# Layer 2's lower products one step later, and the second weights split by ScalarE and VectorE

## The edit

The lower product (`hid_lo` by `w2hi`) moves into a function of its own, `lower_results`, which TensorE runs for step `g - 1` at the end of step `g`, after the hidden values of step `g + 2`. `c_done` is still counted there. VectorE's subtraction gets a wait for the lower product two steps back, whose buffer it overwrites. GpSimd no longer works in this stage: ScalarE copies each chunk of `w2e` to `w2hi`, VectorE subtracts to get `w2lo`; for the first expert all eight chunks come ahead of the steps, for the others one chunk in each of eight steps.

```diff
         @block.gpsimd
         def _(pool):
-            def split(expert):
-                pool.wait_ge(w2_in, 16 * expert + 16)
-                for c in range(HC):
-                    if not is_first(expert):
-
-                        pool.wait_ge(c_done, STEPS * expert - HC + c + 1)
-                    nc.gpsimd.tensor_tensor(w2hi[:, c, :], w2e[:, c * D:(c + 1) * D], keep["ones"][:, 0:1].to_broadcast([P, D]), ALU.mult).then_inc(w2hi_ready, 1)
-                    pool.wait_ge(w2hi_ready, HC * expert + c + 1)
-                    nc.gpsimd.tensor_tensor(w2lo[:, c, :], w2e[:, c * D:(c + 1) * D], w2hi[:, c, :].bitcast(F32), ALU.subtract).then_inc(w2lo_ready, 1)
-
-            split(0)
-            with pool.Fori(1, E) as expert:
-                split(expert)
+            pass
...
                                          start=c == 0 and i % 2 == 0 and wpart is w2hi, stop=False)
+
+            def lower_results(ep, g):
+                c, place = g % HC, g // HC
                 pe.wait_ge(lo_ready, 2 * STEPS * ep + g + 1)
...
                         hidden(ep + 1, g + 2 - 2 * STEPS)
+                    if g:
+                        lower_results(ep, g - 1)
+                    elif not is_first(ep):
+                        lower_results(ep - 1, 2 * STEPS - 1)
 
             over_experts(pe, body)
+            lower_results(E // 2 - 1, 2 * STEPS - 1)
...
+        def chunk_of_weights(ep, g):
+
+            par, at = g // STEPS, g % STEPS
+            if at < 2 and not (is_first(ep) and par == 0):
+                return 2 * ep + par, HC - 2 + at
+            if at >= HC + 2 and not (isinstance(ep, int) and 2 * ep + par == E - 1):
+                return 2 * ep + par + 1, at - HC - 2
+            return None
+
         @block.scalar
         def _(act):
+            def upper_weights(expert, c):
+                act.wait_ge(w2_in, 16 * expert + 16)
+                if not is_first(expert):
+                    act.wait_ge(c_done, STEPS * expert - HC + c + 1)
+                nc.scalar.copy(w2hi[:, c, :], w2e[:, c * D:(c + 1) * D]).then_inc(w2hi_ready, 1)
+
+            for c in range(HC):
+                upper_weights(0, c)
+
...
                     nc.scalar.activation(hid_hi[:, g % 2, :], bank[g % 2][:], ACT.Gelu_apprx_tanh).then_inc(hi_ready, 1)
+                    chunk = chunk_of_weights(ep, g)
+                    if chunk:
+                        upper_weights(*chunk)
...
+            def lower_weights(expert, c):
+                dve.wait_ge(w2hi_ready, HC * expert + c + 1)
+                nc.vector.tensor_tensor(w2lo[:, c, :], w2e[:, c * D:(c + 1) * D], w2hi[:, c, :].bitcast(F32), ALU.subtract).then_inc(w2lo_ready, 1)
+
             low_rank(0, 0)
+            for c in range(HC):
+                lower_weights(0, c)
...
                     dve.wait_ge(hi_ready, 2 * STEPS * ep + g + 1)
+                    if not (is_first(ep) and g < 2):
+                        dve.wait_ge(c_done, 2 * STEPS * ep + g - 1)
                     nc.vector.tensor_tensor(hid_lo[:, g % 2, :], hid[:, g % 2, :], hid_hi[:, g % 2, :].bitcast(F32), ALU.subtract).then_inc(lo_ready, 1)
+                    chunk = chunk_of_weights(ep, g)
+                    if chunk:
+                        lower_weights(*chunk)
```

## The program it belongs to

```python
# _L2_ffn_ref, k = 64 tokens for each expert and sequence
probs = jnp.transpose(jax.nn.softmax(jnp.einsum('ntd,de->nte', x, gate_w), axis=-1), (0, 2, 1))
g, m = jax.lax.top_k(probs, k)
xin = jax.vmap(lambda xb, mb: xb[mb])(x, m)
h = jax.nn.gelu(jnp.einsum('nekd,edf->nekf', xin, w1))
h = jnp.einsum('nekf,efd->nekd', h, w2)
weighted = g[..., None] * h          # then scattered back and added
```

## Baseline

| | before |
|---|---|
| time, median of 3 | 1336.73 us |
| profiled execution, time / span | 1336.4 / 1334.6 us |
| TensorE matmul busy | 1194.2 us (89%) |
| VectorE busy | 954.8 us (72%) |
| ScalarE busy | 638.9 us (48%) |
| GpSimd busy | 311.4 us (23%) |
| mean granted TensorE clock | 0.951 |

### Profiler output for the unedited kernel

The page is one execution under the profiler, slowest core; times in us unless marked ns, Lnnn a source line. Parts: engine busy times, 40 slices in busy tenths (PEclk is TensorE's granted clock), DMA queues, the critical chain, the costliest instruction groups (busy, mean ns, idle before and its releaser), DMA issues. The chain is left out here.

```text
span 1334.6 us, 18915 instructions
## 1 busy us (share of the span) xinstructions
PE 1194.2 (89%) x6046; PEld 924.3 (69%) x6046; DVE 954.8 (72%) x1874; ACT 638.9 (48%) x1152; POOL 311.4 (23%) x276
## 2 busy tenths in 40 slices
PE   2899999999999999885688899999975999999995
PEld 2567777776767676663367778888964787787873
DVE  6867787868696868262958865555545889999875
ACT  2134544444545454443455455555653466665552
POOL 1230505050414122123134232333302111111000
PEclk9899999999999999998669999999996999999997
DMA  6121122212121111100132011110212222222100
GB/s 215 51 64 66 61 80 63 79 63 79 63 79 63 53 43 48 36 13 31 60 109 83 32 64 63 63 63 32 72 48 72 63 80 73 59 72 75 36 17 32
DMA packets 54824, 84.08 MB, mean 63 GB/s; under 512 B 12236, under 2 KB 45020, under 8 KB 50420
## 3 DMA queue, kind: packets, MB, share of 16 engines
q1 hardware_dynamic: 47840, 75.12, 17.8%
q10 hardware_dynamic: 6932, 8.30, 1.8%
HBM read 74.75 MB, written 8.65 MB: 62 GB/s over the span
## 5 line engine op out<-in xcount | busy, mean ns | idle before, releaser
L1568 DVE TENSOR_TENSOR hid_lo<-hid,hid_hi 128x512 fp32r<-128x512 f32 x128 | 93.9, 738 | 99.7 <-ACT hid_hi L1479 99.5
L1478 ACT ACTIVATE hid<-bank 128x512 f32<-128x512 f32 x128 | 76.3, 596 | 130.2 <-PE bank L1404 130.2
L2062 PE MATMUL bank<-hc_part,taps 128*128 128x512 f32 x504 | 134.2, 411 | 0.0
L1421 PE MATMUL bank<-w2hi,hid_hi 128*128 128x256 f32 x512 | 130.3, 287 | 4.3 <-ACT hid_hi L1479 4.3
L1421 PE MATMUL bank<-w2lo,hid_hi 128*128 128x256 f32 x512 | 128.8, 284 | 0.0
L424 ACT ACTIVATE hid<-bank 128x512 f32<-128x512 f32 x64 | 38.2, 596 | 163.1 <-PE bank L772 161.8
L772 PE MATMUL bank<-hg_part,wproj 128*128 128x512 f32 x384 | 109.8, 418 | 4.0 <-DVE hg_part L608 2.7
L2062 PEld LDWEIGHTS bank<-hc_part,taps 128*128 128x128 f32 x504 | 94.5, 192 | 23.6 <-issue 3.2
L1421 PEld LDWEIGHTS bank<-w2hi,hid_hi 128*128 128x128 f32 x512 | 98.1, 192 | 15.3 <-ACT hid_hi L1479 7.6
L772 PE MATMUL bank<-du_part,wfc 128*128 128x512 f32 x384 | 104.1, 412 | 0.6 <-DVE wfc L614 0.6
L772 PE MATMUL bank<-hg_part,w 128*128 128x512 f32 x384 | 101.1, 399 | 1.2 <-ACT hg_part L489 0.9
(11 more groups left out here) (264 smaller groups left out, 2636.6 us busy)
## 6 DMA issues: line engine op xcount, KB each, us to landing
w1raw<-in_L_ffn_w SPq DMA_DIRECT2D x8, 1024.0 KB, 4.8
w2raw<-in_L_ffn_w SPq DMA_DIRECT2D x8, 1024.0 KB, 4.8
w1e<-in_L_ffn_w SPq DMA_DIRECT2D x8, 1024.0 KB, 4.9
w2e<-in_L_ffn_w SPq DMA_DIRECT2D x8, 1024.0 KB, 4.8
w1e<-places SPq DMA_DIRECT2D x32, 256.0 KB, 4.5
xc<-in_xp SPq DMA_DIRECT2D x16, 258.0 KB, 4.0
xu<-in_xp SPq DMA_DIRECT2D x16, 256.0 KB, 3.2
xd<-in_xp SPq DMA_DIRECT2D x16, 256.0 KB, 3.6
```

Source lines behind the costliest of these rows:

```text
L1421: nc.tensor.matmul(sums_of(place, i), hid_hi[:, g % 2, i * P:(i + 1) * P], wpart[:, c, :], start=c == 0 and i % 2 == 0 and wpart is w2hi, ...
L1478: nc.scalar.activation(hid[:, g % 2, :], bank[g % 2][:], ACT.Gelu_apprx_tanh)
L1568: nc.vector.tensor_tensor(hid_lo[:, g % 2, :], hid[:, g % 2, :], hid_hi[:, g % 2, :].bitcast(F32), ALU.subtract).then_inc(lo_ready, 1)
L2062: return nc.tensor.matmul(out, lhsT, rhs, start=start, stop=stop)
```

## Measured

The edit cost 3.5% of the run time.

The changed kernel takes 1383.63 us, median of four runs (1382.23 to 1386.37), against 1336.68 us before (median of four): ratio 1.0346, 95% interval 1.0321 to 1.0372. It is 47 us slower.

What follows compares the result with a forecast made beforehand. The prediction took TensorE to set layer 2's time wherever it does not wait. Before 1336.7 + boundaries 35 + clock 10 + start 2 - removed waits 10 = 1374 us, range 1350 to 1398.

Steps and rivals of the forecast that it cites:

- a release moved behind other work: At 15 boundaries between places, weighing, next Gelu and TensorE's next upper products come 2.35 us later, unhidden: 35 us.
- The clock: After TensorE's idle stretches at the boundaries, a lower granted clock: six repeats at about 1.7 us each, 10 us more.
- The gain: TensorE's waits for the lower half, 10.6 us, mostly in the first pair of experts: removal gives back about 10 us.
- The start: Eight copies ahead of ScalarE's first Gelu may cost 2 us.
- GpSimd's splits: In layer 2, GpSimd, whose splits go away, is not waited for; no gain was counted for them.
- VectorE's new subtractions: VectorE's 64 new subtractions give back a little of what the slack on lower-half waits gains; no separate size.
- The way named to the other side: ScalarE's idle time between Gelus absorbs the boundary, VectorE waits vanish: about 1325 us; faster by over 0.5% given 0.07.

## Review

### Why the prediction held, and which of its terms was mis-sized

**The main cause: a release moved behind other work.** The prediction said that the lower products (`hid_lo` by `w2hi`), moved to the end of the next step, would let go of ScalarE's weighing, the scaling of the sums that eight steps (a place) have finished, 2.35 us later; that ScalarE's next Gelu and TensorE's next upper products (with `hid_hi`) would slip by as much at 15 boundaries between places; and that nothing hides it: 35 us. This is what happened. TensorE's waits for the upper half of the hidden values at these boundaries came to 40.9 us, 2.60 to 3.01 us each, where all such waits of the stage had been 4.0 us: 37 us more. With the late lower products alone the kernel took 1381.45 us; with the whole change kept, and only the weighing moved two steps later in ScalarE's and VectorE's order, it took 1329.95 us in place of 1383.63. So it isn't the late product as such that costs, but the in-order ScalarE that arrives early at work whose input now comes late. At the boundary at 804 us of the changed kernel the next Gelu had its input at 799.24 and its buffer at 800.61, yet ScalarE, idle for 2.88 us, ran the weighing first, at 801.78, and that Gelu at 803.22. The Trainium skill, "PSUM — Partial Sum Buffer", section "Engine vs sequencer instructions", calls ScalarE's and VectorE's queues "strict FIFO"; the trace agrees.

**The clock was the mis-sized term.** The prediction allowed for six stretches at the lower clock, 1.7 us each, 10 us in all, from a single stretch in the trace of before. Twelve of the 15 boundaries had one, some longer than that example, and the stage's granted clock fell from 0.99 to 0.90. TensorE was busy for 20.5 us longer there with the same 1862 matmuls. With spare matmuls in the idle time, which keep the clock at 1.00 and leave ScalarE's wait as it was, the kernel took 1361.06 us, 22.6 us less. That is over twice the term. The Trainium skill, "TensorE: Matmul & The Clock Gate", section "HAM oscillation — how this bites in real kernels", tells of a loop in which each wait drops TensorE to half rate for the work behind it, and puts the cost at half of the throttled time. This trace shows a low clock at 12 of its 15 boundaries, not at each; by the second it would be an estimated 35 us (348 us at a mean of 0.90), and the run measured 22.6: the measurement decides. Part of the difference shows in the trace: behind the boundary at 804 us upper products follow each other every 0.12 us at the upper clock (804.57 to 805.28) and every 0.21 us at the lower one (808.02 to 809.08), which is less than double.

**The gain was about right.** The prediction gave about 10 us back for VectorE's waits that vanish. TensorE's own wait for the lower half fell from 10.6 to 1.5 us, by 9.1 us; that of its weight loads, which begins while the matmuls before them still run, fell from 15.8 to 2.4 us, by 13.4 us.

**The start was about right.** Eight copies ahead of ScalarE's first Gelu were put at 2 us. The first upper product came 3.5 us later in the profile (686.50 against 683.04), but the stage itself began 2.15 us later in that execution (ScalarE's first work at 681.50 against 679.35), which leaves 1.3 us.

**GpSimd's splits** were said not to be waited for, and VectorE's new subtractions to cost a little. With the splits alone moved, the kernel took 1334.84 us, a ratio of 0.9985 (0.9971 to 1.0): no difference that the runs can tell.

In the profiled executions the stage grew by 48.2 us, from its first upper product to its last lower one: 27.75 us more idle (37 more for the upper half, 9 less for the lower half) and 20.46 us more busy, the part of the lower clock. With 1.3 us at the start that is 49.5 us of the 49.9 by which these two executions differ; the medians of the runs differ by 47.0. The forecast, 1374 us in a range of 1350 to 1398, was 10 us low, and that is mostly the clock. The way named to the other side, ScalarE's idle time between Gelus taking up the boundary, did not come about: the idle time lay ahead of the weighing, where it could not be used.

### What to carry to other kernels

When a product is put off by a step, look at everything that its semaphore releases: consumers that stay at their old place in an in-order engine will stop and hold up the work behind them, as ScalarE's weighing did here; move them by at least as many steps. The wait at such a hand-over is the length of the chain (here 2.6 to 3.0 us from a place's last lower product to the upper product that needs the Gelu behind the weighing) less the work that the bottleneck engine still has queued, so count that work before and after, side duties included. Where TensorE would stand idle for some microseconds again and again, price the slower clock that may follow, not the idle time alone.

### What the runs showed of the hardware that was not expected

At eight of the 15 boundaries of the changed kernel the clock fell only after TensorE had taken up work again, at one of them almost two microseconds behind a wait of 2.73 us; and a load of 165 useless matmuls, added in the waits, made the changed kernel 22.6 us faster. Three boundaries with waits just as long (2.81, 2.88 and 2.60 us) had no low clock behind them; the runs do not show why.

VectorE got faster as GpSimd fell silent. Groups of VectorE's instructions (busy, mean ns), before, and in the changed kernel:

```profile
L1568 DVE TENSOR_TENSOR hid_lo<-hid,hid_hi 128x512 fp32r<-128x512 f32 x128 | 93.9, 738 | 99.7 <-ACT hid_hi L1479 99.5
...
L1536 DVE TENSOR_REDUCE wstat<-y_all 128x1 f32<-128x2048 f32 x2 | 4.6, 2286 | 0.1
L1548 DVE TENSOR_SCALAR y_all<-y_all 128x2048 f32<-128x2048 f32 x2 | 3.3, 1633 | 0.0
```

```profile
L1593 DVE TENSOR_TENSOR hid_lo<-hid,hid_hi 128x512 fp32r<-128x512 f32 x128 | 88.5, 691 | 141.6 <-PE bank L1416 128.7 <-ACT hid_hi L1493 11.7
...
L1559 DVE TENSOR_REDUCE wstat<-y_all 128x1 f32<-128x2048 f32 x2 | 4.6, 2286 | 0.1
L1571 DVE TENSOR_SCALAR y_all<-y_all 128x2048 f32<-128x2048 f32 x2 | 2.4, 1222 | 0.0
```

The subtraction of two SBUF operands fell from 738 to 691 ns in the mean, the scaling of 128 x 2048 from 1633 to 1222 ns, and the reduction stayed at 2286 ns. With the splits alone moved the first two took 690 and 1222 ns; with the late lower products alone, where GpSimd keeps the splits, 855 and 1758 ns. The Trainium skill, "SBUF — State Buffer", section "Who interferes with whom", says that VectorE's instructions with two SBUF inputs compete with GpSimd's reads for a shared port, that its two-port ones compete with GpSimd too, and that its reduction never does on this chip; the traces agree with the times of all three groups.
